# Next x and context fetched inside the last layer, adapter bias added by a product, output store left to run into the next batch

### What does this kernel compute?

```python
# x: (2, 1024, 256), ctx: (2, 77, 256); four layers, each an attention and a feed-forward part
x = x + tanh(g_xattn[i]) * attention_i(layernorm(x), ctx)
x = x + tanh(g_ffn[i]) * ffn_i(layernorm(x))
# the feed-forward part of the last layer; N = 8 adapters; here x is layernorm(x)
base = x @ W_base + b_base
h = relu(x @ W_enc[n] + b_enc[n]);  recon = h @ W_dec[n] + b_dec[n]
losses[n] = mean((recon - x) ** 2);  adp = connected_idx[argmin(losses)]
mid = relu(x @ W_down[adp] + b_down[adp])
out = base + mid @ W_up[adp] + b_up[adp]
```

### Which lines change?

- The stage of its own for store and load is gone, and with it one meeting. The next context and x are loaded at the head of the last layer's second stage, ahead of the encoder weights in the same queue; x lands in a tile of its own, XIN, from which the first layer reads.
- The next context is normalised and transposed between the encoder's steps.
- The chosen up bias is no longer picked by eight steps on DVE and added to x. The one-hot row is transposed, and a product of nine rows (eight biases and the base bias) goes into the same PSUM sums as base and adapter.
- The result goes to OUT, stored in four parts as they become ready; the first layer of the next batch waits for the store in its last stage.
- At the end of the two large attentions the last projections go to other PSUM banks, and DVE makes the low parts of the last half before it adds the half before.

```diff
-        LAYER_STAGES = [..., ["prep3", "adapt"], ["store"]]
+        LAYER_STAGES = [..., ["prep3", "adapt"]]
...
-                    pool.tensor_tensor(X[:], X[:], rowb[:, bias_row, :]...broadcast_to([P, TT, D]),
+                    pool.tensor_tensor(X[:], XIN[:], rowb[:, bias_row, :]...broadcast_to([P, TT, D]),
...
-        ln_stage("ln0x")
+            XIN = sb("x_in", [P, TT, D])
+        ln_stage("ln0x", src=XIN)
...
+        @part(sp_parts, "bit")
+            sp.wait_ge(stored, 64)
...
                 project_out(pe, last - 1, 1, PV)
-                pe.wait_ge(x_add, 2 * last - 1)
-                project_out(pe, last, 0)
-                pe.wait_ge(x_add, 2 * last)
-                project_out(pe, last, 1, PV)
+                project_out(pe, last, 0, BANKS[0])
+                project_out(pe, last, 1, BANKS[1])
...
-                    add_out(dve, last - 1, i, (PJ, PV)[i])
-                for i in range(2):
-                    (low part of half i: OTl = ON - OTh)
-                add_out(dve, last, 0)
-                add_out(dve, last, 1, PV)
+                    if i:
+                        end_low(dve, 0)
+                add_out(dve, last - 1, 0)
+                end_low(dve, 1)
+                add_out(dve, last - 1, 1, PV)
+                add_out(dve, last, 0, BANKS[0])
+                add_out(dve, last, 1, BANKS[1])
...
         @part(sp_parts, "ln3f")
         def _(sp, b):
+            load_context(sp, b)
+            load_rows(sp, b)
             for c in range(DC):
                 sp.dma_start(eraw[:, c, :]...).then_inc(ew_in, 16)
...
         @part(pe_parts, "route")
             for u in range(NU + 1):
                 (encoder products of step u)
+                if u == 1:
+                    context_transposes(pe)
                 v = u - 1
+                    if v == 1:
+                        pe.wait_ge(ctx_hi, 3)
+                        pe.wait_ge(ctx_lo, 2)
...
         @part(act_parts, "route")
+                if u == 1:
+                    context_high(act)
...
         @part(dve_parts, "route")
         def _(dve, b):
+            context_stats(dve)
             for u in range(NU + 1):
...
+                if u == 1:
+                    context_low(dve)
...
-            sp.dma_start(bups[:]..., A["L3_ffn_b_up"]...broadcast_to([P, AE * D])).then_inc(aw_sel_in, 16)
+            sp.dma_start(bias_rows[0:AE, :], A["L3_ffn_b_up"]).then_inc(bias_in, 16)
+            sp.dma_start(bias_rows[AE:AE + 1, :], A["L3_ffn_b_base"]...).then_inc(bias_in, 16)
...
         @part(dve_parts, "adapt")
-            choose([(bup, lambda n: bups[:, n, :])])
-            dve.tensor_tensor(bup[0][:], bup[1][:], rowb[:, BBASE, :], ALU.add).then_inc(ad_row, 1)
-            dve.wait_ge(ad_row, 1)
-            dve.scalar_tensor_tensor(XN[:], bup[0]...broadcast_to([P, TT, D]), gate, X[:], ALU.mult, ALU.add)
-            dve.wait_ge(ad_row, 2)
             for q in range(4):
-                xt = XN[:, 2 * q:2 * q + 2, :].rearrange("p t d -> p (t d)")
+                xt, ot = (two tiles of X, two tiles of OUT)
                 dve.wait_ge(ad_ps, q + 1)
-                dve.scalar_tensor_tensor(xt, BANKS[q], gate, xt, ALU.mult, ALU.add).then_inc(ad_x, 1)
+                dve.scalar_tensor_tensor(ot, BANKS[q], gate, xt, ALU.mult, ALU.add).then_inc(ad_x, 1)
...
         @part(act_parts, "adapt")
+            act.wait_ge(hot_one, 1)
+            act.wait_ge(hot_ps, 1)
+            act.activation(hot_t[0:AE, :], BANKS[6][0:AE, 0:P], ACT.Copy).then_inc(hot_sb, 1)
...
         @part(pe_parts, "adapt")
                 (base products)
+            pe.wait_ge(a_steps, ARGMIN_STEPS)
+            pe.transpose(BANKS[6][0:AE, 0:P], hot[:], ident[:]).then_inc(hot_ps, 1)
+            pe.wait_ge(hot_sb, 1)
+            pe.wait_ge(bias_in, 32)
+            for t in range(TT):
+                pe.matmul(acc[t], hot_t[:], bias_rows[:], start=False, stop=False)
             pe.wait_ge(pick_lo, 1)
...
         @part(sp_parts, "store")
-            sp.dma_start(out[...], XN[:]).then_inc(stored, 16)
+            for q in range(4):
+                sp.wait_ge(ad_x, q + 1)
+                sp.dma_start(out[...][:, 2 * q:2 * q + 2, :], OUT[:, 2 * q:2 * q + 2, :]).then_inc(stored, 16)
+            sp.wait_ge(load_x, 16)
...
             with sp.Fori(0, NB) as b:
                 run(sp, "sp", b, sp_parts)
+            sp.wait_ge(stored, 64)
```

More of the change, by code:

```diff
@@ L147, in flamingo_kernel @@
                  PB[:, 0:512], PB[:, 512:1024], PB[:, 1024:1536], PT[:, :], PV[:, :]]
-        LAYER_STAGES = [["prep0", "ln0f", "bitq", "bit"], ["attn1", "moe"], ["attn2", "rwkv"], ["prep3", "adapt"], ["store"]]
+        LAYER_STAGES = [["prep0", "ln0f", "bitq", "bit"], ["attn1", "moe"], ["attn2", "rwkv"], ["prep3", "adapt"]]
         TOGETHER = {"prep0": ("ln0x", "prep0", "attn0"), "attn1": ("ln1x", "attn1"), "moe": ("ln1f", "router", "moe"),
                     "attn2": ("ln2x", "attn2"), "rwkv": ("out2", "ln2f", "rwkv"),
-                    "prep3": ("ln3x", "prep3", "attn3"), "adapt": ("ln3f", "route", "adapt"),
-                    "store": ("store", "load", "stored")}
+                    "prep3": ("ln3x", "prep3", "attn3"), "adapt": ("ln3f", "route", "adapt", "store")}
         ends = {k: life.enter_context(nc.semaphore(f"{k}_stage_end")) for k in ("pe", "act", "dve", "pool", "sp")}
@@ L179, in flamingo_kernel @@
         meetings = [(life.enter_context(nc.semaphore(f"layer{n}_arrived")),
-                     life.enter_context(nc.semaphore(f"layer{n}_cleared"))) for n in range(LAYERS + 1)]
+                     life.enter_context(nc.semaphore(f"layer{n}_cleared"))) for n in range(LAYERS)]
         def end_layer(eng, me, n):
@@ L192, in flamingo_kernel @@
         signals_of = []
+        stored = life.enter_context(nc.semaphore("x_stored"))
         def next_layer():
             nonlocal sem_scope, layer_signals
-            signals_of.append(layer_signals + list(ends.values()))
+            signals_of.append(layer_signals + list(ends.values()) + ([] if signals_of else [stored]))
             sem_scope.close()
@@ L215, in run_first_load @@
         def run_first_load(eng, me, parts):
-            if "load" in parts:
-                parts["load"](eng, None)
-            end_layer(eng, me, LAYERS)
+            if "first" in parts:
+                parts["first"](eng, None)
+            end_layer(eng, me, LAYERS - 1)
         pe_parts, act_parts, dve_parts, pool_parts, sp_parts = {}, {}, {}, {}, {}
@@ L340, in flamingo_kernel, with ln_stage @@
         ln_full = {}
-        def ln_stage(name, feature_major=True, XF=None, gamma=None):
+        def ln_stage(name, feature_major=True, XF=None, gamma=None, src=X):
             twice = gamma is not None
@@ L361, in _ @@
                 chain = Chain(dve, chain_of)
-                norm_stats(dve, chain, lambda t: X[:, t, :], TT, twice=twice)
+                norm_stats(dve, chain, lambda t: src[:, t, :], TT, twice=twice)
                 for t in range(DT):
-                    dve.tensor_scalar(XN[:, t, :], X[:, t, :], rstd[:, t:t + 1], nmr[:, t:t + 1],
+                    dve.tensor_scalar(XN[:, t, :], src[:, t, :], rstd[:, t:t + 1], nmr[:, t:t + 1],
                                       ALU.mult, ALU.add).then_inc(rows, 1)
@@ L376, in apply_others @@
                 for t in range(DT, TT):
-                    act.activation(XN[:, t, :], X[:, t, :], ACT.Identity, scale=rstd[:, t:t + 1],
+                    act.activation(XN[:, t, :], src[:, t, :], ACT.Identity, scale=rstd[:, t:t + 1],
                                    bias=nmr[:, t:t + 1]).then_inc(applied, 1)
@@ L901, in _ @@
                 if bias_row is not None:
-                    pool.tensor_tensor(X[:], X[:], rowb[:, bias_row, :].unsqueeze(1).broadcast_to([P, TT, D]),
+                    pool.tensor_tensor(X[:], XIN[:], rowb[:, bias_row, :].unsqueeze(1).broadcast_to([P, TT, D]),
                                        ALU.add).then_inc(biased, 1)
@@ L924, in by_cols @@
                                       A[name].rearrange("(c p) e -> p c e", p=P)[:, :, g * P:(g + 1) * P])
-        ln_stage("ln0x")
+        with buffers():
+            sb("below_rows", [P, 31598])
+            XIN = sb("x_in", [P, TT, D])
+        ln_stage("ln0x", src=XIN)
         with buffers():
@@ L999, in pe_ternary, with _ @@
             pe.matmul(PV[:, 0:3], ones[:], wabs[:], start=True, stop=True).then_inc(bw_sum, 1)
+        @part(sp_parts, "bit")
+        def _(sp, b):
+            sp.wait_ge(stored, 64)
         @part(dve_parts, "bitq")
@@ L1902, in add_out, with end_low @@
                 dve.scalar_tensor_tensor(d_, bank, scalar, d_, ALU.mult, ALU.add).then_inc(x_add, 1)
+            def end_low(dve, i):
+                q = slice(i * D, (i + 1) * D)
+                dve.wait_ge(hi_end, i + 1)
+                dve.tensor_tensor(OTl[last % 2][:, q], ON[:, q], OTh[last % 2][:, q].bitcast(F32), ALU.subtract
```

(96 more changed lines are left out.)

### What did one profiled run look like?

One profiled execution on the slowest core, in us unless ns is written; L12 is line 12 of the kernel. 1 busy time (PEld: TensorE's weight loads), 2 busy tenths in 40 slices (PEclk: granted clock), 3 DMA queues, 4 the chain that ended last, 5 costly groups with the idle time before them and its releaser, 6 DMA issues.

```text
span 3002.0 us, 38642 instructions
## 1 busy us (share of the span) xinstructions
PE 2426.3 (81%) x14610; PEld 1717.0 (57%) x14610; DVE 1729.3 (58%) x2874; ACT 1057.7 (35%) x1602; POOL 1526.5 (51%) x904
## 2 busy tenths in 40 slices
PE   2865899698899999658758559987978999995685
PEld 1763555487555555358557445546865555553574
DVE  4467555556555555565636675546565555556566
ACT  1322344122344444344522224431223444443344
POOL 1422678321577888425135137872236788782340
PEclk9688999799899999879858789997989999997797
DMA  3000000200000000000220010002100000000020
GB/s 99 25 1 27 13 3 3 85 23 27 22 3 13 6 8 3 11 11 4 50 86 2 1 32 8 4 6 80 43 16 13 10 8 10 3 3 11 11 53 30
DMA packets 101268, 64.86 MB, mean 22 GB/s; under 512 B 21113, under 2 KB 100320, under 8 KB 100832
## 3 DMA queue, kind: packets, MB, share of 16 engines
q1 hardware_dynamic: 101088, 62.47, 7.5%
HBM read 60.36 MB, written 2.10 MB: 21 GB/s over the span
## 4 chain that ended last, share of the span: by engine, by line
PE 71%; DVE 17%; ACT 4%; issue 3%; POOL 2%; DMA 1%; SPq 1%; DVEq 0%; PEldq 0%; POOLq 0%; ACTq 0%
PE PA L1505 13%; PE PA L1490 7%; PE PB L1490 7%; PE PTV L230 5%; PE PTV L1455 4%; PE PTV L232 4%; PE PTV L231 4%; PE PA L230 4%; PE PA L231 3%; PE PA L232 3%; PE PB L230 3%; DVE neg_max_parts L1873 3%; PE PB L231 2%; PE PB L232 2%; DVE stats L294 2%
## 5 line engine op out<-in xcount | busy, mean ns | idle before, releaser
L1330 POOL TENSOR_TENSOR p_sum<-p_sum,p 128x1024 f32<-128x1024 f32 x280 | 666.2, 2379 | 145.2 <-ACT p L1795 127.4
L1873 DVE TENSOR_REDUCE neg_max_parts<-PTV 128x2 f32<-128x1024 f32 x368 | 451.2, 1226 | 415.0 <-PE PTV L1455 414.9
L1505 PE MATMUL PA<-p,v 128*64 128x512 f32 (+1 forms) x1728 | 422.0, 603 | 6.3 <-ACT o_raw L1776 6.3
L1795 ACT ACTIVATE p<-PA 128x1024 f32<-128x1024 f32 x192 | 197.1, 1027 | 478.2 <-PE PA L1490 474.6
L1505 PEld LDWEIGHTS PA<-p,v 128*64 128x64 f32 (+1 forms) x1728 | 107.2, 136 | 180.1 <-issue 131.6
L1455 PE MATMUL PTV<-k_hi,q_hi 64*128 64x512 f32 x736 | 170.9, 459 | 34.4 <-DVE neg_max_parts L1873 34.2
L1795 ACT ACTIVATE p<-PB 128x1024 f32<-128x1024 f32 x192 | 196.2, 1022 | 1.6 <-PE PB L1490 1.5
L1891 DVE RECIPROCAL inv_sums<-PB 128x256 f32<-128x256 f32 x88 | 150.6, 1734 | 29.1 <-PE PB L1512 29.1
L394 PE MATMUL PA<-ident,XN 128*128 128x128 f32 x168 | 43.0, 436 | 152.6 <-DVE XN L364 152.6
L1455 PEld LDWEIGHTS PTV<-k_hi,q_hi 64*128 64x128 f32 x736 | 70.6, 187 | 151.1 <-issue 95.0
L1330 POOL TENSOR_TENSOR p_sum<-p,p 128x1024 f32<-128x1024 f32 x48 | 113.9, 2372 | 63.4 <-ACT p L1795 63.4
(11 more groups left out here) (571 smaller groups left out, 7225.1 us busy)
## 6 DMA issues: line engine op xcount, KB each, us to landing
experts_raw<-in_L_ffn_w_dram SPq DMA_DIRECT2D x48, 256.0 KB, 4.1
experts_raw<-in_L_ffn_w_dram SPq DMA_DIRECT2D x12, 512.0 KB, 5.9
X<-in_x_dram SPq DMA_DIRECT2D x3, 1024.0 KB, 8.8
qk_raw<-in_L_xattn_Wq_dram SPq DMA_DIRECT2D x24, 128.0 KB, 2.2
prep_raw<-in_L_xattn_Wk_dram SPq DMA_DIRECT2D x16, 128.0 KB, 2.3
prep_raw<-in_L_xattn_Wv_dram SPq DMA_DIRECT2D x16, 128.0 KB, 2.4
prep_raw<-in_L_xattn_WqT_dram SPq DMA_DIRECT2D x16, 128.0 KB, 2.4
prep_raw<-in_L_xattn_Wo_dram SPq DMA_DIRECT2D x16, 128.0 KB, 2.4
```

What stands on the lines that cost most here:

```text
L1330: pool.tensor_tensor(PS[g % 2][:], first, PR[s % R][:], ALU.add).then_inc(add_p, 1)
L1505: ins = pe.matmul(OB[ROWS[hd], :], V[n // 2 % 2][0:kk, c, (n % 2) * P + hd * DH:(n % 2) * P + (hd + 1) * DH], PR[s % R][0:kk, hd, :], star ...
L1795: act.activation(PR[s % R][:], src, ACT.Exp).then_inc(ex, 1)
L1873: dve.tensor_reduce(NMX[g % 2][:, i % 2, :, i // 2], both, AX.X, ALU.max, negate=True).then_inc(m_red, 1)
```

### How long did it take before?

| | |
|---|---|
| median of 3 runs | 3003.48 us (3002.42 to 3005.16) |
| profiled execution, its own time | 3003.77 us |
| span of its trace | 3002.0 us |
| busy: PE, DVE, ACT, POOL | 81%, 58%, 35%, 51% |
| granted TensorE clock, mean | 0.892 |
| chain that ended last | PE 71%, DVE 17%, ACT 4%, issue 3%, DMA 1% |
| store of the output | x2, 1024 KB each, 5.2 us from issue to landing |
| load of x | x3, 1024 KB each, 8.8 us |
| load of all adapters' up biases, broadcast | x2, 1024 KB each, 11.5 us |

### Faster or slower?

Run time stayed within half a per cent, down by 0.43%.

The changed kernel takes 2991.21 us (median of 5 runs, 2990.1 to 2991.76) against 3005.16 us of the kernel before beside it: a ratio of 0.9957, 95% interval 0.9944 to 0.9969. By the ratio it is 13 us faster (the two medians lie 14.0 us apart); 25.5 us had been forecast. Its profiled span is 2989.1 us against 3002.0 us, so the two traces can be laid side by side.

The account below looks back on a forecast made before the run. PE fills 81% of the span, but where the change acts engines wait for transfers and small context steps, or DVE works alone. Sum: 3003.5 - 11 - 9.5 - 10 - 5 + 10 = 2978 us, range 2969 to 2988.

Parts of the forecast that it names:

- Boundary and tail: Last add to next batch's statistics, 17.7 us, about 11 saved; 14.5 us after the final add, about 9.5 saved.
- the meeting and the loop's jump: Between the batches, the part of the 17.7 us boundary said to stay, some 6.5 us by the gaps around them.
- Attention ends: Two adds of 0.69 us leave the path to the last projection in four attentions, about 1.2 us each, 5 in all.
- Bias: Adapter's end: last add 6.3 us sooner without DVE's bias work, mid products delayed about 1.5; 5 saved a batch, 10 in all.
- a risk: Adapter's end: bias product at half clock holds the mid products, 6 us a batch, counted only in the strongest opposite case.
- Given back in the encoder: Encoder start: split about 3 us later, ACT work and a PE wait about 2; 5 lost a batch, 10 in all.
- The other half of the term: Encoder start: 1 MB of x ahead of the weights, 8.8 us to land, starts POOL's split about 3 us later.
- the bad case: Exposed x load (8.8), context chain (10.3), held mid products (6): 25 us a batch against 35.5 gain, 3018 us; slower 0.03.

### Why was the prediction right or wrong?

The direction was right; the size, 25.5 us forecast and 13 measured (0.9957 of the time before, interval 0.9944 to 0.9969), was not, and 2991.21 us lay outside the range of 2969 to 2988. The main cause of the gain is the emptied stretch behind each batch's last add: 21.5 us less in the two traces, 18.4 to 7.8 us between the batches and 15.3 to 4.4 us at the end. Most of it is bought: 12.8 us came back in the encoder stage, which had to take in the load and the context's small steps. With only the loads and the context put back to the end, the boundary and the tail grew by 16.0 us, the encoder shrank by 12.2 us, and the kernel took 0.9976 of the time before (0.9966 to 0.9986): moving them is worth some 4 to 6 us net. The rest of the gain is the store in parts and one meeting less (5.5 us by the traces), the attentions' ends (5.3) and the bias (4.7).

Of the 12.6 us between forecast and traces, 5.3 are the bias, 2.8 the encoder stage, 1.6 the later start and 4.2 stretches that the change hardly touches; the boundary, the tail and the attentions' ends gave 1.3 more than forecast.

Point by point (a value's high part is its rounded copy, its low part what is left of it; the mid products are those with the picked down matrix, and the up matrix's come behind them):

- Boundary and tail, forecast 11 and 9.5 us saved by taking the transfers and the context out of the stretch between the batches: right, 10.6 and 10.9 measured. Of the meeting and the loop's jump 6.5 us were to stay; 7.1 us did.
- Attention ends, forecast 1.2 us in each of four from two adds that leave the path to the last projection: right, 1.3 each. Made alone on the kernel before, this part gave 0.9983 (0.9974 to 0.9992), 5.1 us.
- Bias, forecast 5 us saved in a batch: the step that failed is that the bias product, put ahead of the mid products, delays them by about 1.5 us; it was 4.7 and 4.4. The end without DVE's picks came out as forecast and more: from the second mid low part to the last add's start 9.6 us became 2.7. But everything ahead of it, from the sum of the losses to that mid low part, grew from 14.9 and 15.0 to 19.6 and 19.4 us. Two things had been left out of the sum. ACT copies the transposed one-hot row, which the bias product needs, before it copies the picked down matrix, and has to wait for PE's base products to end; the down matrix's low part came 1.2 us later for it in the first batch, and 2.4 in the second, where the base products also ran at the lower clock until 6.7 us after the sum of the losses (3.7 before). And the granted clock fell during the bias product in the first batch and behind it in the second (0.54 of full for the next 3.4 us), so that one mid product followed the other after 0.43 us, not 0.23. The mid products, done ahead of the up matrix's low part before the change, now ended behind it: the first mid low part came 4.0 and 2.6 us after that, not 1.17. The forecast had named this as a risk, with 6 us a batch, and had not put it into the sum. With the bias product behind the mid products and the row's copy behind the down matrix's, the stretch from the losses to the last add took 18.5 us in both batches, 6.1 less than before the change, and the kernel 0.9935 (0.9922 to 0.9949). With the whole bias part undone it took 0.9972 (0.9963 to 0.9982). So the part was worth 2.3 us a batch where it was put, and about 6 where it does not stand in the way. No run moves the copy alone or the product alone.
- Given back in the encoder, forecast 5 us a batch, measured 6.4: the step that failed is that the context's 3.4 us on DVE fit into its 3.90 us of idle time. The sum counted idle time of DVE and did not ask what POOL does in it. POOL was splitting the decoder's weights, and two-input steps of 0.15 us on 77 elements lasted until POOL's operation ended, one of them 4.42 us; the chain took 10.6 and 10.9 us. The trace of before had a sign of it: the hidden layer's low part took 2.42 us beside a POOL operation of 4.58 us, and 0.69 us later in the stage. With the chain moved behind POOL's splits it took 3.34 us and the losses came 2.7 and 2.2 us sooner. The other half of the term, the load of x ahead of the encoder's weights, was forecast to move POOL's start by 3 us, and did by 1.8 and 2.1; with x behind the weights that went to 0.3, and the losses came only 0.6 and 0.9 us sooner, because the chain on DVE was then the last to end. With the chain moved alone, 3.7 and 4.2 us of the 6.4 were left; no run has both moves, and none divides the rest between the load of x and the steps that the encoder's loop then bears.
- Not in the sum: the first batch starts 1.6 us later. From the end of the context's last step it is 2.4 us to the first statistics, 0.5 before; between them stand clears of semaphores, more of them since the last layer's meeting serves for the first load too. With the loads and the context back at the end, the stretch behind the context's last step between the batches grew as well, from 4.5 to 6.7 us. That the clears are the cause is likely and not shown.
- Not in the sum: 4.2 us more in stretches whose instructions are all but unchanged. 6.8 us were lost in the bodies of the four large attentions and 2.6 won elsewhere. The windows of one attention of the first batch, in the kernel before and then in the changed one, show where:

```profile
745.00:791.00 46.00, 29.46 (x162) 21.84 (x162) 31.35 (x70) 14.30 (x24) 16.59 (x21) 0.76 0.12 38
791.00:1245.79 454.79, 444.66 (x2871) 261.12 (x2870) 244.53 (x240) 192.16 (x238) 359.71 (x199) 1.00 0.02 6
```

```profile
742.98:794.80 51.82, 34.05 (x169) 25.47 (x170) 32.55 (x71) 14.93 (x24) 18.91 (x22) 0.71 0.11 34
794.80:1246.63 451.83, 443.11 (x2864) 260.08 (x2863) 243.24 (x239) 191.42 (x237) 356.96 (x198) 1.00 0.02 6
```

(After the stretch and its length come the busy times of PE, PEld, DVE, ACT and POOL; the third number from the end is the granted clock.) The clock stays at 1.00 from 46.0 us after the start in one trace and from 51.8 us in the other. The profiles of all the kernels here have this stretch at 500.8 to 504.0 us, and the kernel with the attentions' ends alone has 5.8 us more in the four bodies of its profile though its repeated times won 5.1. Whether the change shifts these instants or the profiled executions merely fell apart is not settled.

The sum of what the traces show: -21.5 + 12.8 - 4.7 - 5.3 + 1.6 + 4.2 = -12.9 us.

On the steps beside POOL the Trainium skill, SBUF — State Buffer, sections "Terms" and "Who interferes with whom", says that the vector engine and GpSimd share one pair of ports, that it is an exclusive lock held for a whole instruction, and that a vector operation with both inputs in SBUF contends with GpSimd's reads. The trace agrees: the two-input step took 4.42 us beside a POOL operation of 4.55, and it was 0.15 us for one-input steps beside POOL and 0.15 to 0.16 for all steps on the 77 rows' one element with POOL at rest. On the order of the loads the Trainium skill, DMA: Bandwidth & Descriptors, section "Queues, rings and completion order", says that each DMA engine takes the descriptors of the SP queue in ring order. The traces agree, the weights landing 6.9 us after their issue behind x, 3.8 in the kernel before and 3.6 with x issued behind them.

### What carries over to other kernels?

- Work moved into an engine's idle time is not free because the engine is idle: look at what its neighbours run in that stretch. Small dependent two-input vector steps beside long GpSimd operations took 11 us in place of 3.4; the same steps later in the stage, with GpSimd at rest, took 3.34 us.
- A product that replaces vector work must be placed where nothing later in the engine's order waits for what stands behind it. Here the same product was worth 2.3 us a batch ahead of the mid products and 6 behind them. The small copy that feeds it counts too: waiting for it held the picked down matrix 1.2 and 2.4 us of the 4.7 and 4.4 lost.
- A risk that the forecast can name and price belongs into the sum with the part that is likely; here the held mid products were priced at 6 us a batch as the bad case, 1.5 in the sum, and cost some 4.5.
- In a kernel whose clock rises and falls, judge an effect of 5 us by the repeated times, and use the profile for the site alone: one profiled execution can have its gain hidden by 5 us of clock elsewhere.

### What did the runs show of the hardware?

- A two-input DVE step issued while a POOL operation that reads SBUF was running ended with it, within 0.02 us: 1.82 us beside 1.90 us (one input on POOL) and 4.42 beside 4.55 us (two inputs), both of 77 rows by one element. One of 128 rows by 512, which takes 0.69 us alone, took 2.42 us and ended 0.5 us after the POOL operation. Steps of DVE with one input from SBUF took 0.15 us beside POOL.
- A 77 KB load took 5.08 us behind a 1 MB store in the same queue, and 2.5 us, issue to first use, behind four stores of 256 KB issued over the 2.5 us ahead of it.
- The sixteen passes of the bias product, 9 rows by 256 columns in fp32, took 0.21 us each with the clock at full (2.4 GHz). In the five profiles of kernels that have this product, in ten adapter stages, the clock fell to its lower level (1.2 GHz) 2.2 to 5.0 us after the product began; in the second batch of the changed kernel PE had been busy for 6.38 of the 6.80 us ahead of the fall. In the eight stages with the product ahead of the mid products the fall came before these ended, in the eight without it there it came after them.
